# Two thirds of the left factors of the first three tiles are loaded during the first gathers, and the order of the first steps and of the last one is changed

## The diff under test

Features 0 to 31 of tiles 0, 1 and 2 get a path of their own. As soon as the first 32 gathers have landed, TensorE transposes these 32 rows, ScalarE copies them to `x_full`, and the queue stores them and reads left factors 0 to 3 of the tile back, tile after tile. After the 48th gather tile 0 is transposed whole as before, but for these three tiles only rows 32 to 47 are stored and only factors 4 and 5 are read. The waits of the multiplications follow: pair 0 wants the early factors, pair 3 and the first pair of layer 1 the late ones. The right factors of tile 0 now come before its mix, and the transpose of tile 1 right after it; the split of tile 1 moves from j = 6 and 7 to j = 1 and 2 in step 0. The low part and the sum of layer 0 of tile 0 move from the end of step 0 to behind pair 1 of step 1. In step 32 the relu (from j = 6) and the sum (from j = 7) of layer 1 of tile 30 move to j = 4, in front of that step's first product.

```diff
--- before.py
+++ after.py
@@ -57,6 +57,9 @@
 ROW_BLOCKS = 2
 LEFTS = 3

+FE = 32
+NAE = FE // U
+

 PE_TRANSPOSE = 1
 PE_MIX = 8
@@ -69,6 +72,8 @@
 DVE_SUM1 = 7
 DVE_LOW_Y = 13
 DVE_SUM0 = 14
+ACT_SPLIT_X_FIRST = 1
+DVE_LOW_X_FIRST = 2

 PICK_RIGHT = {0: 0, 1: 1, 2: 2, 3: 3, "mix": 4}
 PICK_MIX = 5
...
@@ -208,6 +218,10 @@
         W0_DMAS = 2 * sum(2 * b + 1 for b in range(NBX))
         W1_DMAS = NA * NBY

+        def left_count(t):
+
+            return 16 * (NA * (t + 1) - NAE * min(t + 1, LEFTS))
+
         def layer_closed(engine, s, layer):

             js = range(NP0) if layer == 0 else range(NP0, NP)
@@ -239,19 +253,31 @@
             sp.dma_start(top1[HID:P, 0, :], wt1[0:HID, :]).then_inc(small_in, 16)
             sp.dma_start(top1[0:DENSE, 0, :], wt1[HID + P:HID + P + DENSE, :]).then_inc(small_in, 16)

+            def bring_left(slot, a):
+                return sp.dma_start(left[:, slot * NA + a, :],
+                                    x_dram[slot, U * a:U * (a + 1), :].unsqueeze(0).broadcast_to([V, U, COLS]))
+
+            sp.wait_ge(w_copied, 2 * (len(SPLIT) + len(NATIVE)))
+            sp.wait_ge(w_los, 1)
+            sp.wait_ge(picks, 1)
+            for t in range(LEFTS):
+                sp.wait_ge(early_stored, t + 1)
+                sp.dma_start(x_dram[t, 0:FE, :], x_full[0:FE, :]).then_inc(early_saved, 16)
+                sp.wait_ge(early_saved, 16 * (t + 1))
+                for a in range(NAE):
+                    bring_left(t, a).then_inc(early_in[t], 16)
             for t in range(TILES):
                 slot = t % LEFTS
+                some = FE if t < LEFTS else 0
                 sp.wait_ge(x_stored, t + 1)
-                sp.dma_start(x_dram[slot], x_full[0:F, :]).then_inc(x_saved, 16)
+                sp.dma_start(x_dram[slot, some:F, :], x_full[some:F, :]).then_inc(x_saved, 16)
                 sp.wait_ge(x_saved, 16 * (t + 1))
                 if t >= 1:
-                    sp.wait_ge(left_in, 16 * NA * t)
+                    sp.wait_ge(left_in, left_count(t - 1))
                 if t >= LEFTS:
                     sp.wait_ge(multiplied, AT[t - LEFTS + 1, NP - 1] + 1)
-                for a in range(NA):
-                    sp.dma_start(left[:, slot * NA + a, :],
-                                 x_dram[slot, U * a:U * (a + 1), :].unsqueeze(0).broadcast_to([V, U, COLS])) \
-                        .then_inc(left_in, 16)
+                for a in range(some // U, NA):
+                    bring_left(slot, a).then_inc(left_in, 16)
             sp.wait_ge(top_act, TOP_CHUNKS + 1)
             sp.dma_start(out.rearrange("b o -> o b"), y_out[:]).then_inc(stored, 16)
             sp.wait_ge(stored, 16)
@@ -259,9 +285,10 @@
         @block.gpsimd
         def _(pool):
             def gather(m, f):
+                signal = early_rows if m == 0 and f < FE else gathered[m]
                 nc.gpsimd.indirect_dma_start(
                     rows[:, f, m % ROW_BLOCKS * K:(m % ROW_BLOCKS + 1) * K], None, tables[f],
-                    bass.IndirectOffsetOnAxis(ap=idx[:, m, f:f + 1], axis=0)).then_inc(gathered[m], 16)
+                    bass.IndirectOffsetOnAxis(ap=idx[:, m, f:f + 1], axis=0)).then_inc(signal, 16)

             def low(s, j):
                 n = PART_AT[s, j]
@@ -303,10 +330,21 @@
             pe.wait_ge(dense_c, 1)
             pe.wait_ge(pad0, 1)

+            def transpose_early(t):
+                if t == 0:
+                    pe.wait_ge(early_rows, 16 * FE)
+                else:
+                    pe.wait_ge(early_stored, t)
+                for k in range(KT):
+                    last = nc.tensor.transpose(x_bank[0:FE, k * P:(k + 1) * P], rows[:, 0:FE, t * KT + k], ident[:])
+                last.then_inc(early_transposed, 1)
+
             def transpose(t):
                 m = t // TPB
+                if t == 0:
+                    pe.wait_ge(early_stored, LEFTS)
                 if t % TPB == 0:
-                    pe.wait_ge(gathered[m], 16 * F)
+                    pe.wait_ge(gathered[m], 16 * (F if m else F - FE))
                 if t >= 1:
                     pe.wait_ge(x_stored, t)
                     pe.wait_ge(x_lo, t)
@@ -370,15 +408,18 @@
                 nc.tensor.matmul(acc, w_hi[:, n, 1, :], prod_lo[:, part % PARTS, 1, :], start=False, stop=closes) \
                     .then_inc(parts_done, 1)

+            for t in range(LEFTS):
+                transpose_early(t)
             transpose(0)
-            make_mix(0)
             for g in range(NGX):
                 make_right(0, g)
+            make_mix(0)
+            transpose(1)
             late = []
             for s in range(TILES + 1):
                 for j in range(NP):
                     if s + 1 < TILES:
-                        if j == PE_TRANSPOSE:
+                        if j == PE_TRANSPOSE and s >= 1:
                             transpose(s + 1)
                         if j == PE_MIX:
                             make_mix(s + 1)
@@ -469,8 +510,12 @@
                 slot = n % RING
                 if j in FIRST:
                     dve.wait_ge(right_ready, group_count(t, max(g)))
-                if j == 0:
-                    dve.wait_ge(left_in, 16 * NA * (s + 1))
+                if j == 0 and s < LEFTS:
+                    dve.wait_ge(early_in[s], 16 * NAE)
+                if j == 0 and s >= LEFTS or s < LEFTS and j < NP0 and max(x for x in a if x != MIX) >= NAE:
+                    dve.wait_ge(left_in, left_count(s))
+                if j == NP0 and t < LEFTS:
+                    dve.wait_ge(left_in, left_count(t))
                 if n >= RING:
                     ps, pj = ALL[n - RING]
                     if KINDS[ps][pj] == "N":
@@ -541,16 +586,19 @@
                 for j in range(NP):
                     if present(s, j):
                         multiply(s, j)
-                    if j == DVE_LOW_X and s + 1 < TILES:
+                    if j == (DVE_LOW_X if s else DVE_LOW_X_FIRST) and s + 1 < TILES:
                         low_x(s + 1)
-                    if j == DVE_SUM1 and s >= 2:
+                    if j == (DVE_SUM1 if s < TILES else NP0 - 1) and s >= 2:
                         sum_z(s - 2)
                     if j == DVE_SUM1 + 2 and s >= 2 and (s - 2) % TPB == TPB - 1:
                         reduce_z((s - 2) // TPB)
-                    if j == DVE_LOW_Y and s < TILES:
+                    if j == DVE_LOW_Y and 0 < s < TILES:
                         low_y(s)
-                    if j == DVE_SUM0 and s < TILES:
+                    if j == DVE_SUM0 and 0 < s < TILES:
                         sum_y(s)
+                    if s == 1 and j == 1:
+                        low_y(0)
+                        sum_y(0)
                     if j == DVE_SUM0 + 2 and s < TILES and s % TPB == TPB - 1:
                         reduce_y(s // TPB)
             sum_z(TILES - 1)
@@ -583,8 +631,16 @@
             act.wait_ge(bias_in, 16 * 2)
             act.wait_ge(w_los, 1)

+            def store_early(t):
+                act.wait_ge(early_transposed, t + 1)
+                if t >= 1:
+                    act.wait_ge(early_saved, 16 * t)
+                nc.scalar.copy(x_full[0:FE, :], x_bank[0:FE, :]).then_inc(early_stored, 1)
+
             def split_x(t):
                 act.wait_ge(transposed, t + 1)
+                if t == 0:
+                    act.wait_ge(early_saved, 16 * LEFTS)
                 if t >= 1:
                     act.wait_ge(right_ready, group_count(t - 1, NGX - 1))
                     act.wait_ge(mix_made, t)
@@ -617,15 +673,17 @@
                 layer_closed(act, t + 1, 1)
                 nc.scalar.activation(acc1[:], acc1[:], ACT.Relu, bias=bias1[:]).then_inc(z_relu, 1)

+            for t in range(LEFTS):
+                store_early(t)
             split_x(0)
             store_mix(0)
             for s in range(TILES + 1):
                 for j in range(NP):
                     if present(s, j) and KINDS[s][j] == "P":
                         high(s, j)
-                    if j == ACT_RELU1 and s >= 2:
+                    if j == (ACT_RELU1 if s < TILES else NP0 - 1) and s >= 2:
                         relu_z(s - 2)
-                    if j == ACT_SPLIT_X and s + 1 < TILES:
+                    if j == (ACT_SPLIT_X if s else ACT_SPLIT_X_FIRST) and s + 1 < TILES:
                         split_x(s + 1)
                     if j == ACT_RELU0 and s < TILES:
                         relu_y(s)
```

More of the change, by code:

```diff
@@ L164, in build @@
         x_saved = sem("x_saved")
+        early_stored = sem("early_stored")
+        early_saved = sem("early_saved")
+        early_in = [sem(f"early_in{t}") for t in range(LEFTS)]
+        early_rows = sem("early_rows")
+        early_transposed = sem("early_transposed")
         left_in = sem("left_in")
```

## The program it belongs to

```python
e = jnp.stack([tbl_f[ids[:, f]] for f in range(48)], axis=1)     # (512, 48, 32), written out table by table
x0 = jnp.transpose(x, (0, 2, 1)); xk = x0                        # x is e
for i, (W, b) in enumerate(((W0, b0), (W1, b1))):
    fv = xk.shape[2]
    cross = jnp.einsum('bkf,bkg->bkfg', x0, xk).reshape(x.shape[0], K, F * fv)
    z = jax.nn.relu(jnp.einsum('bkc,cd->bkd', cross, W) + b)
    if i != 1:
        xk, direct = jnp.split(z, 2, axis=2)
    else:
        direct = z
    results.append(direct)
out = jnp.concatenate(results, axis=2).sum(axis=1)
h = jnp.concatenate([z, dense_ctx], axis=1)                      # z is out, (512, 192)
h = jnp.maximum(h @ W_top1 + b_top1, 0.0)
h = jnp.maximum(h @ W_top2 + b_top2, 0.0)
y = h @ W_top3
```

## Where the time went without the edit

| what | value |
| --- | --- |
| time, median of 3 (lowest to highest) | 1036.47 us (1035.77 to 1036.82) |
| the profiled execution, its time / its span | 1038.11 us / 1036.3 us |
| PE busy | 947.2 us, 91% |
| POOL busy | 854.2 us, 82% |
| DVE busy | 749.5 us, 72% |
| ACT busy | 413.4 us, 40% |
| PE transposes, L315 | x128, mean 286 ns, idle before them 60.9 us, ended by DMA rows<-in_tbl,idx |
| chain that ended last | PE 90%, POOL 5%, DMA 2%, issue 2%, SPq 1% |
| first main matmul of step 1, PE L360, in the timeline | starts at 100.62 us |
| gathers, L262 | x192, mean 964 ns |
| PE busy from 200 to 400 us | 200.00 us |
| PE busy from 65 to 98 us | 16.05 us |

### One profiled run, no edit

How to read it: one execution, slowest core, us unless ns; L and a number is a source line. 1 busy time by engine, 2 the same in 40 slices (tenths; PEclk the granted TensorE clock), 3 DMA queues, 4 the chain that set the end, 5 groups by cost and what they waited for, 6 DMA issues and landing times.

```text
span 1036.3 us, 9650 instructions
## 1 busy us (share of the span) xinstructions
PE 947.2 (91%) x3196; PEld 595.4 (57%) x3196; DVE 749.5 (72%) x752; ACT 413.4 (40%) x530; POOL 854.2 (82%) x480
## 2 busy tenths in 40 slices
PE   0016999999999999999999999999999999999989
PEld 0003666666666666666666666666666666666655
DVE  2205887777788887777788877777787888787760
ACT  0402444433443444443343444343345455555432
POOL 6745998888679888888678988888679999999971
PEclk9999999999999999999999999999999999999999
DMA  6223222232122232222112322222112222222000
GB/s 149 43 60 82 70 69 69 70 70 48 39 53 66 69 70 69 70 69 55 41 45 66 70 69 68 70 69 66 35 38 61 65 65 65 65 65 65 1 1 0
DMA packets 44727, 61.62 MB, mean 59 GB/s; under 512 B 9414, under 2 KB 18102, under 8 KB 44679
## 3 DMA queue, kind: packets, MB, share of 16 engines
q1 hardware_dynamic: 34754, 56.16, 21.3%
q0 software_dynamic: 6144, 3.16, 2.3%
q10 hardware_dynamic: 3780, 1.70, 0.7%
HBM read 57.83 MB, written 3.15 MB: 59 GB/s over the span
## 4 chain that ended last, share of the span: by engine, by line
PE 90%; POOL 5%; DMA 2%; issue 2%; SPq 1%; DVE 0%; ACT 0%; DVEq 0%; POOLq 0%; ACTq 0%
PE acc L353 22%; PE acc L354 21%; PE acc L360 13%; PE acc L362 13%; PE acc L370 6%; PE acc L369 6%; PE right L336 6%; POOL rows L262 4%; PE x_bank L315 1%; DMA left<-x_dram 1%; PE mix_bank L322 1%; PE right L410 1%; SPq L252 1%; DMA x_dram<-x_full 0%; DVE prod L493 0%
## 5 line engine op out<-in xcount | busy, mean ns | idle before, releaser
L269 POOL TENSOR_TENSOR prod_lo<-prod,prod_hi 128x1024 fp32r<-128x1024 f32 x282 | 668.4, 2385 | 120.0 <-ACT prod_hi L606 118.2
L493 DVE TENSOR_TENSOR prod<-right,left 128x1024 f32<-128x1024 f32 x512 | 606.7, 1220 | 190.5 <-PE acc L354 135.0
L606 ACT CAST prod_hi<-prod 128x1024 fp32r<-128x1024 f32 x282 | 296.2, 1050 | 533.8 <-DVE prod L493 518.6
L360 PE MATMUL acc<-prod_hi,w_hi 128*128 128x512 f32 x564 | 264.3, 469 | 13.6 <-ACT prod_hi L606 9.7
L353 PE MATMUL acc<-prod,w_full 128*128 128x512 f32 x524 | 270.0, 597 | 0.0
L354 PE MATMUL acc<-prod,w_full 128*128 128x512 f32 x524 | 268.2, 593 | 0.0
L362 PE MATMUL acc<-prod_hi,w_lo 128*128 128x512 f32 x564 | 223.1, 396 | 0.0
L262 POOL DMA_INDIRECT rows<-in_tbl,idx x192 | 185.1, 964 | 37.6 <-issue 28.6
L354 PEld LDWEIGHTS acc<-prod,w_full 128*128 128x128 f32 x524 | 99.7, 190 | 127.5 <-issue 127.5
L360 PEld LDWEIGHTS acc<-prod_hi,w_hi 128*128 128x128 f32 x564 | 107.0, 190 | 68.3 <-issue 35.2
L369 PE MATMUL acc<-prod_lo,w_hi 128*128 128x512 f32 x282 | 137.6, 488 | 0.0
(11 more groups left out here) (55 smaller groups left out, 332.8 us busy)
## 6 DMA issues: line engine op xcount, KB each, us to landing
left<-x_dram SPq DMA_DIRECT2D x192, 256.0 KB
rows<-in_tbl,idx POOLq DMA_INDIRECT x192, 2.4
x_dram<-x_full SPq DMA_DIRECT2D x32, 96.0 KB, 1.9
left<-in_L_rec_W ACTq DMA_DIRECT2D x24, 64.0 KB
prod<-in_L_rec_W SPq DMA_DIRECT2D x18, 64.0 KB
top<-in_W_top SPq DMA_DIRECT2D x1, 512.0 KB, 4.6
left<-in_picks SPq DMA_DIRECT2D x1, 384.0 KB, 3.5
top<-in_W_top SPq DMA_DIRECT2D x1, 256.0 KB, 5.2
```

Of the source, the lines that this page charges most:

```text
L269: nc.gpsimd.tensor_tensor(prod_lo[:, n % PARTS], prod[:, AT[s, j] % RING], prod_hi[:, n % PARTS].bitcast(F32), ALU.subtract).then_inc(lo_r ...
L360: nc.tensor.matmul(acc, w_hi[:, n, e, :], prod_hi[:, part % PARTS, e, :], start=(first and e == 0), stop=False)
L493: nc.vector.tensor_tensor(prod[:, slot], r, two, ALU.mult).then_inc(multiplied, 1)
L606: nc.scalar.copy(prod_hi[:, n % PARTS], prod[:, AT[s, j] % RING]).then_inc(hi_ready, 1)
```

## Forecast, written ahead of the run

The prediction took the left factors' way through DRAM to bound the start. Savings of 12.0 us at the start, 0.5 for the clock and 0.3 in the last step gave 1023.7 us, range 1019.5 to 1028.0.

## On the chip

The kernel now needs 1.1% less time.

| what | before | changed |
| --- | --- | --- |
| time, median | 1036.12 us | 1024.97 us |
| lowest to highest of four | 1035.62 to 1036.82 us | 1024.48 to 1025.24 us |
| the profiled execution, time / span | 1038.11 / 1036.3 us | 1024.48 / 1022.7 us |

The ratio is 0.9891, with a 95% interval of 0.9874 to 0.9908: the change saves 11.15 us. The two profiled executions lie further apart, 13.63 us: the one of before took longer than any of its four timed runs (1038.11 against at most 1036.82 us), that of the changed kernel was the fastest of its four. Readings of the two traces therefore have to be held against more than one profile.

The account below looks back on a forecast made before the run.

Parts of the forecast that it names:

- the start: Up to the first main matmul of step 1: it comes at 88.6 us against 100.62, 12.0 us saved.
- an earlier rise of the clock: After a shorter idle stretch of TensorE: the full clock may come a little sooner, 0.5 us.
- the last step: TensorE waits 3.88 us there for the sum; with relu and sum moved in front, only 0.3 us is counted as saved.
- the wait before step 1: Tile 1's right factors come at 94.11, its first product only at 97.55, released by the left factors.
- That the saving reaches the end: From step 1 on TensorE has no gap, so all that is saved before reaches the end; nothing inside the steps changes.
- The first product: Pair 0 of tile 0 needs only its right factors and starts near 71.5 instead of 80.31 us, 8.8 us earlier.
- Step 0, from first product to right factors of tile 1: 13.8 us before; four transposes of 0.286 us leave it, so 12.7 remain and these right factors come at 84.2.
- From right factors of tile 1 to the first main matmul of step 1: 0.5, two products with 2.5, low part and sum with 1.4 us: from 84.2 to 88.6.
- The collision of reads and gathers: Early reads slow the last 16 gathers to 2.73 us each: 29 us later, about 1052 us; chance of slower 0.03.

## Looking back

### Why the prediction was right

The prediction was that TensorE, which has no gap from step 1 on, is held up at the start by left factors that come back from DRAM, that four early factors of six take that wait away for the first two tiles, and that the kernel falls by 12.8 us (12.0 at the start, 0.5 for an earlier rise of the clock, 0.3 in the last step) from 1036.5 to 1023.7 us, within 1019.5 to 1028.0. It fell by 11.15 us, from 1036.12 to 1024.97 us.

**The main cause is the early loading of left factors: it takes TensorE's wait before step 0, which went back to the left factors, from 9.7 to 1.1 us.** With the early loads but the old order of the first steps (and the new last step) the kernel took 1027.15 us beside 1037.51 for the one before, 10.4 us less. With the new order and no early loads it took 1034.52, 3.0 us less, and its first product still waited 9.80 us for the left factors. The last step, put back alone, gave TensorE a wait of 3.89 instead of 3.31 us and a time that can't be told from the changed kernel's.

**Of the wait before step 1** the prediction said that it, too, is a wait for left factors. That is right only for a small part. Before the change the first product of step 1 started 3.4 us after its right factors (97.55 - 94.11), but VectorE waited for the left factors in the last 0.76 us of that only; ahead of it stood the low part and the sum of layer 0. With the early loads and the old order it still started 2.7 us after them, and TensorE's wait fell from 4.9 to 4.1 us. With the new order, which moves low part and sum behind two products, it started 0.4 us after them and TensorE's waits there came to 2.7 us without early loads, 2.9 with them. The prediction's sum had the new order in it, so its number does not suffer from this.

Over both steps TensorE's waits were 14.6 us before, 5.2 with the early loads alone, 11.4 with the new order alone and 3.7 with both. Alone the two take away 9.4 and 3.2 us, together 10.9, not 12.6: in part they remove the same waiting. The times, 10.4 and 3.0 against 11.15 us, point the same way, but with intervals of 1.3 to 1.8 us to either side they don't show it.

**That the saving reaches the end,** because TensorE has no gap from step 1 on, held. From the first main matmul of step 1 to that of step 32 the kernel before needed 897.90 us (998.52 - 100.62) and the changed one, in its two profiles, 897.00 and 896.56; 0.57 us of that is the shorter wait in the last step, for which the prediction had 0.3. Nothing was given back.

**The first product** was predicted at 71.5 and came at 72.00 and 70.20 in the two profiles, 8.3 and 10.1 us before the old 80.31. The first whole transpose started 0.79 us later than before in the first profile (68.27 against 67.48), and from it to the first product it took 3.73 us where the prediction had 4.0, since the right factors no longer stand behind the mix. In the second profile GpSimd had no gather of 2.7 us near 35.8, against 0.94 us for the others, so all behind it came 1.8 us sooner. The kernel before, the first profile of the changed one and three others have that long gather (2.5 to 2.7 us). The prediction used it as the price of reads running beside gathers. It has nothing to do with them: no left factor was read before 49 us in any profile.

**Step 0, from first product to right factors of tile 1,** was put at 12.7 us and took 11.6 (83.57 - 72.00) in the first profile and 13.3 (83.53 - 70.20) in the second. Two terms were missed or mis-sized here. One is a cost of the new order: ScalarE stores the mix before it makes the first high part, and the mix is now made after the right factors, so the first high part starts 2.2 us after the first product's start (70.20 to 72.39) and not 1.3 (80.31 to 81.57), which is 0.9 us. The other is the clock. The prediction gave 0.5 us for an earlier rise. In the five profiles with early loads and the new order two plain fp32 matmuls of step 0 in a row took 1.02 us from the start in one, and 1.91 until about 77 to 81 in the others, and the distance from first whole transpose to the first main matmul of step 1 was 19.6 in the first and 21.3 to 22.1 in the rest. The two paces are those of 2.4 and 1.2 GHz; the granted clock on record for this stretch is 1.00 in both profiles of the changed kernel, so it is the pace that tells them apart. The Trainium skill, page "TensorE: Matmul & The Clock Gate", section "What's actually happening", says that the number of matmuls at the lower clock at a kernel's start varies from run to run. The traces agree, here at the start of step 0: of two profiles of one program one had the high pace from the first main matmul at 75.29 on, the other only from about 77. A kernel with 48 matmuls added during the last gathers, 1025.04 us beside 1024.93, did not test what the full clock is worth, since TensorE then idled for 5.23 us and its granted clock was 0.50 afterwards.

**From right factors of tile 1 to the first main matmul of step 1** the prediction had 4.4 us: 0.5, two products with 2.5, low part and sum with 1.4. It took 4.29 us (87.86 - 83.57), and 4.27 in the second profile.

**The collision of reads and gathers** was the prediction's way to a slower kernel: if each of the last 16 gathers took 2.73 us, the start would move by 29 us (16 times 1.77, the excess over the mean of 0.96, is 28). It is real in kind and small in size. The gathers were issued as before, one every 1.25 us. Only the last landing was later: 3.06 to 3.71 us instead of 2.33 to 2.43 when the reads of tile 2 were issued within 0.55 us of it. With early loads for only two tiles it took 2.35. So the prediction's sum lacked a cost of 0.7 to 1.4 us, and nothing near the 29 us was seen.

**The sum, checked.** The distance from the first whole transpose to the first main matmul of step 1 was 33.14 us before and 21.34 in the second profile, 11.8 less. Minus 0.75 for the later landing of the last gather (3.08 - 2.33), plus 0.57 in the last step, that is 11.6 us, against 11.15 and 10.98 us (1035.91 - 1024.93) in the times. The spans of these two profiles differ by more, 14.2 us (1036.3 - 1022.1): 1.8 us is the long gather that the second one lacks, and 0.8 us more was saved between the two steps, by what is not known. In the prediction's own terms, its 12.8 us less the 0.9 for the late high part and 0.75 for the landing, plus the 0.3 by which the right factors came sooner, give 11.4. That this comes so near to 11.15 is in part luck, as the clock's term is not the same in two profiles and the single times of one kernel range over 0.8 to 4 us. How the last half microsecond splits is not settled.

### What to carry to other kernels

Where a pipeline's first stage waits for data that makes a round trip through DRAM, ask what part of it can go before the last input is there: here 32 of 48 features, stored and read back while 16 gathers ran, freed some 10 us for twelve short transposes, three copies and three stores more on engines that were idle. Two tiles would have done: with early loads for tiles 0 and 1 alone the kernel took 0.9883 of the time before, against 0.9891 with three. What is worth moving is decided by the wait that ends last in the first two steps, but a wait that ends last can be short: of the 3.4 us before step 1 only 0.76 were the left factors', and 2.7 stayed when these were in place. Two remedies for partly the same wait don't add up in full. Before the difference of two single profiles is explained, look at a second profile of the same kernel: here two profiles of one program put the same stretch at 19.6 and 21.3 us.

### What the runs showed of the hardware

A 96 KB store to DRAM took 1.9 us to land in the kernel before. In the changed one the first 64 KB store of 32 rows, with nothing ahead of it, landed after 1.6 us; the second and third come behind four reads of 256 KB in the same queue, and landed after 4.7 and 4.8 us. The group of the DMA view, for the stretch from 44 to 90 (operation, engine, count, KB each, median us to landing), of the changed kernel and then of before:

```profile
x_dram<-x_full SPq DMA_DIRECT2D x3, 64.0 KB, 4.7
```

```profile
x_dram<-x_full SPq DMA_DIRECT2D x2, 96.0 KB, 1.9
```

So early tile after early tile took 7.2 to 7.3 us (reads issued from 51.01, 58.22 and 65.52), and the third one reached into the last gather. The Trainium skill, page "DMA: Bandwidth & Descriptors", section "Latency and other measured facts", says that the access time of HBM, which dominates a DMA's fixed cost, is ten times its mean under high load; the trace has the longer landing, but no run here tells whether memory, queue or engines cause it.

The granted clock of a stretch and the pace of its matmuls can disagree. In the kernel with 48 matmuls added during the last gathers both said 1.2 GHz from 72 to 77: 0.50, and 0.43 us from one matmul of a split pair (kind P) to the next. In the second profile of the changed kernel the same stretch shows 1.00, though its split matmuls start at 74.08, 74.51 and 74.93, the same pace. Its line of that stretch (busy times of five engines, then granted clock, DMA share, GB/s):

```profile
72.00:77.00 5.00, 4.23 (x10) 2.35 (x9) 4.23 (x6) 3.34 (x5) 3.33 (x2) 1.00 0.43 115
```

For a few microseconds the distance between equal matmuls is the reading to go by, since the kernel's time is made of it; why the record differs is not shown.
